# Splitting the experts' weights at other places of attention, and two square roots ahead of a rounding

### What is the reference?

```python
x = x + xattn(layernorm(x), ctx_768, ...)   # 16 heads of 64, 4096 keys: softmax(q k^T / 8) v, then Wo
x = x + attn(layernorm(x), ...)             # recurrence over 256 positions, 16 heads, out_w, then a norm
x = x + ffn(layernorm(x), ...)              # 8 experts, top 2 of them, and a shared expert
...
for e in range(E):                          # inside ffn, xs = xt * weights
    h = silu(einsum('tkd,hd->tkh', xs, w1[e]) + b1[e])
    x2 = einsum('tkh,dh->tkd', h, w2[e]) + b2[e]
    x3 = einsum('tkd,hd->tkh', xs, w3[e]) + b3[e]
    y = y + sum(x2 * x3 * mask[:, :, None], axis=1)
```

### Which lines change?

It has three parts.

1. **Places of the split.** A table `SPLIT_AT` takes the place of `PIECE_HI` and `PIECE_LO`. The pieces that SP loads in a quad at its calls 0, 1 and 2 are now split at places 4, 9 and 12 (they were at 3, 6 and 10), and the piece of call 3 at place 0 of the next quad (it was at place 14 of its own). SP's wait ahead of call 3 is for the scores of place 12, one later than it was. The number of splits, loads and stores is the same.
2. **ACT in the expert part.** `hidden` is cut in two: the silus, and `hidden_hi`, the rounding. The first root of the second half's norms now stands between the silus and the rounding of step 5, and the second root right behind that rounding, ahead of step 6 (it stood behind step 6's rounding).
3. **Where small tiles lie.** The tiles of the choice of experts (`lg`, `cand`, `sc2`, `hot`, `mx`, `sm`, `wm`) are now parts of `seq`, a tile whose content has been used by then. Their instructions are the same.

```diff
+        lg, cand, sc2, hot = [seq[:, HR * E * i:HR * E * (i + 1)].rearrange("p (r e) -> p r e", e=E) for i in range(4)]
...
-        PIECE_HI, PIECE_LO = {3: 0, 6: 1, 10: 2, 14: 3}, {3: 0, 6: 1, 10: 2, 14: 3}
+        SPLIT_AT = {0: -1, 4: 0, 9: 1, 12: 2}
+
+        def piece_at(it, t):
+            n = first_piece(it) + SPLIT_AT[t] if t in SPLIT_AT else -1
+            return n if it >= 1 and 0 <= n < PIECES else None
...
-                sp.wait_ge(s_ps, 2 * (it * PER + 12))
+                sp.wait_ge(s_ps, 2 * (it * PER + 13))
                 next_piece(it, 3)
...
-                    if t in PIECE_HI and piece_number(it, PIECE_HI[t]) is not None:
-                        act.wait_ge(piece_in, 16 * (piece_number(it, PIECE_HI[t]) + 1))
+                    if piece_at(it, t) is not None:
+                        act.wait_ge(piece_in, 16 * (piece_at(it, t) + 1))
                         act.activation(piece_hi[:, :], piece[:, :], ACT.Copy).then_inc(piece_hi_done, 1)
...
             hidden(5)
             root_of(nbb, 1, st_b[2])
+            hidden_hi(5)
+            root_of(nc4, 1, st_c[2])
             hidden(6)
-            root_of(nc4, 1, st_c[2])
+            hidden_hi(6)
...
-                    if t in PIECE_LO and piece_number(it, PIECE_LO[t]) is not None:
-                        pool.wait_ge(piece_hi_done, piece_number(it, PIECE_LO[t]) + 1)
+                    if piece_at(it, t) is not None:
+                        pool.wait_ge(piece_hi_done, piece_at(it, t) + 1)
```

More of the change, by code:

```diff
@@ L64, in program @@
         selv = qm[:, 0:4, :].rearrange("p a n -> p (a n)").rearrange("p (e c) -> p e c", e=16)
-        last_slot, wTs0, zs, lg, cand, sc2, hot, mx, sm, wm = room(
-            ("last_slot", [P, 2, 6, DM], F32R), ("wTs0", [P, 2, 2, W], F32R), ("zs", [P, 2, W], F32),
-            *[(x, [P, HR, E], F32) for x in ("lg", "cand", "sc2", "hot")], ("mx", [P, HR], F32), ("sm", [P, HR], F32), ("wm", [P, HR, 2 * E], F32))
+        last_slot, wTs0, zs = room(("last_slot", [P, 2, 6, DM], F32R), ("wTs0", [P, 2, 2, W], F32R), ("zs", [P, 2, W], F32))
+        lg, cand, sc2, hot = [seq[:, HR * E * i:HR * E * (i + 1)].rearrange("p (r e) -> p r e", e=E) for i in range(4)]
+        mx, sm = seq[:, 128:128 + HR], seq[:, 128 + HR:128 + 2 * HR]
+        wm = seq[:, 256:256 + 2 * HR * E].rearrange("p (r e) -> p r e", e=2 * E)
         *_, wT1, wTs1, yacc1 = room(("spare", [P, 60 * 256], F32), ("wT1", [P, 2, W], F32), ("wTs1", [P, 2, 2, W], F32R), ("yacc1", [P, 2, W], F32))
@@ L240, in program @@
         first_piece = lambda it: PIECE_PLACES * (it - 1)
-        PIECE_HI, PIECE_LO = {3: 0, 6: 1, 10: 2, 14: 3}, {3: 0, 6: 1, 10: 2, 14: 3}
-        def piece_number(it, place):
-            n = first_piece(it) + place
-            return n if it >= 1 and n < PIECES else None
+        SPLIT_AT = {0: -1, 4: 0, 9: 1, 12: 2}
+        def piece_at(it, t):
+            n = first_piece(it) + SPLIT_AT[t] if t in SPLIT_AT else -1
+            return n if it >= 1 and 0 <= n < PIECES else None
         OPS = [(1, 0)] + [op for X in range(NX) for op in ((3, X), (1, X + 1), (2, X)) if op[1] < NX]
@@ L1114, in hidden, with hidden_hi @@
                     act.activation(hT[:, X % 2, m, :], hT[:, X % 2, m, :], ACT.Silu, bias=be[:, expert_of(X), 0, m:m + 1]).then_inc(h_ready, 1)
+            def hidden_hi(X):
                 for m in range(2):
@@ L1292, in _ @@
                 hidden(X)
+                hidden_hi(X)
             copy_y(3)
@@ L1303, in _ @@
             hidden(7)
+            hidden_hi(7)
             shared_silu(1, 2)
```

### What did one profiled run look like?

How to read it: one execution, slowest core, us unless ns; L and a number is a source line. 1 busy time by engine, 2 the same in 40 slices (tenths; PEclk the granted TensorE clock), 3 DMA queues, 4 the chain that set the end, 5 groups by cost and what they waited for, 6 DMA issues and landing times.

```text
span 2127.0 us, 48136 instructions
## 1 busy us (share of the span) xinstructions
PE 2007.3 (94%) x19790; PEld 1521.8 (72%) x19790; DVE 1548.7 (73%) x1998; ACT 1252.0 (59%) x1640; POOL 1469.5 (69%) x742
## 2 busy tenths in 40 slices
PE   6999999999999998999999999999999988779798
PEld 5777777777777776777777777777777754337577
DVE  6677777777677776777777777777777757888756
ACT  5666666666666675766676767666666663022322
POOL 3777777777777776777777767777777745645435
PEclk9999999999999999999999999999999999789899
DMA  6301021211111112101010131010100020304334
GB/s 176 82 12 39 29 58 43 76 31 41 31 41 31 41 38 78 51 21 51 21 51 22 48 88 51 22 51 19 29 14 19 4 81 1 120 1 163 124 136 142
DMA packets 67351, 115.80 MB, mean 54 GB/s; under 512 B 9504, under 2 KB 49952, under 8 KB 64704
## 3 DMA queue, kind: packets, MB, share of 16 engines
q1 hardware_dynamic: 67136, 112.73, 17.9%
HBM read 95.07 MB, written 17.63 MB: 53 GB/s over the span
## 4 chain that ended last, share of the span: by engine, by line
PE 76%; DVE 12%; issue 5%; DMA 2%; POOL 2%; ACT 1%; SPq 1%; POOLq 0%; ACTq 0%; DVEq 0%
PE ps L518 18%; PE ps L510 16%; PE ps L484 12%; PE ps L473 10%; PE ps L502 6%; PE ps L687 5%; DVE amx L1337 4%; DVE Otn L1359 2%; PE ps L464 1%; DMA we_split<-piece 1%; DVE V L1322 1%; PE ps L533 1%; POOL qm L1816 1%; PE ps L670 1%; PE ps L568 1%
## 5 line engine op out<-in xcount | busy, mean ns | idle before, releaser
L1879 POOL TENSOR_TENSOR acc<-acc,PR 128x1024 f32<-128x1024 f32 x472 | 1132.0, 2398 | 328.7 <-ACT PR L1200 290.3
L1337 DVE TENSOR_REDUCE amx<-ps 128x2 f32<-128x1024 f32 x512 | 623.0, 1218 | 223.4 <-PE ps L502 218.1
L1200 ACT ACTIVATE PR<-ps 128x1024 f32<-128x1024 f32 x512 | 518.8, 1019 | 200.1 <-PE ps L510 200.1
L518 PE MATMUL ps<-PR,V 128*64 128x256 f32 x4096 | 501.4, 387 | 0.4 <-ACT PR L1200 0.3
L518 PEld LDWEIGHTS ps<-PR,V 128*64 128x64 f32 x4096 | 272.2, 137 | 167.9 <-issue 31.9
L1058 ACT ACTIVATE ps<-NM 128x1024 f32<-128x1024 f32 x231 | 236.3, 1025 | 183.6 <-DVE V L1322 167.6
L510 PE MATMUL ps<-qh,KH 64*128 64x256 f32 x2048 | 312.1, 297 | 28.9 <-ACT ps L1058 28.6
L484 PE MATMUL ps<-wv,C 64*128 64x256 f32 x4608 | 320.5, 284 | 1.2
L484 PEld LDWEIGHTS ps<-wv,C 64*128 64x128 f32 x4608 | 310.7, 190 | 12.0 <-issue 4.3
L473 PE MATMUL ps<-C,wk 64*128 64x512 f32 x2304 | 306.6, 393 | 2.7 <-DVE wk L1611 1.6
L510 PE MATMUL ps<-ql,KH 64*128 64x256 f32 x2048 | 295.0, 280 | 0.0
(11 more groups left out here) (186 smaller groups left out, 1964.4 us busy)
## 6 DMA issues: line engine op xcount, KB each, us to landing
we<-we_split SPq DMA_DIRECT2D x12, 1536.0 KB, 7.3
wk<-wk_split SPq DMA_DIRECT2D x60, 192.0 KB, 3.3
wv<-wv_split SPq DMA_DIRECT2D x30, 384.0 KB, 5.1
bc<-wm_rows SPq DMA_DIRECT2D x32, 256.0 KB, 4.3
craw<-in_ctx SPq DMA_DIRECT2D x28, 256.0 KB, 3.8
piece<-in_we SPq DMA_DIRECT2D x48, 128.0 KB, 2.1
we_split<-piece_hi SPq DMA_DIRECT2D x48, 128.0 KB, 2.1
we_split<-piece SPq DMA_DIRECT2D x48, 128.0 KB, 2.9
```

What stands on the lines that cost most here:

```text
L518: mm = pe.matmul(psO[half(h), :], V[:, c * KT + 2 * hf + k, hd * DH:hd * DH + DH], PR[:, slot, h, k, :], start=(first and hf == 0 and k == ...
L1200: act.activation(PR[:, pr_slot(t, hf), :, :, :].rearrange("p h k n -> p (h k n)"), ps[:, bank:bank + 2, :].rearrange("p h n -> p (h n)"), ...
L1337: dve.tensor_reduce(amx[:, :, t, c], first_max(n) if pair == 0 else psG, AX.X, ALU.max).then_inc(g_max, 1)
L1879: pool.tensor_tensor(flat(acc[:, :, :, :]), flat(acc[:, :, :, :]), flat(PR[:, pr_slot(t, hf), :, :, :]), ALU.add).then_inc(acc_done, 1)
```

### What were the times without the change?

| | |
|---|---|
| median of 3 runs | 2123.47 us (2119.86 to 2131.11) |
| profiled execution, device time | 2128.82 us |
| span of the profiled execution | 2127.0 us |
| busy: PE, PEld, DVE | 94%, 72%, 73% |
| busy: ACT, POOL | 59%, 69% |
| attention, first exponent of quad 0 to last exponent of quad 15 | 59.7 to 1791.8 us |

### Faster or slower?

The kernel now needs 1.5% less time.

The change takes the time from 2121.72 us (median of 4 runs) to **2090.48 us** (4 runs, 2089.51 to 2092.04). The ratio is 0.9845, with a 95% interval of 0.9814 to 0.9875: faster by 1.2 to 1.9%. The forecast was 2093 us. The profiled execution took 2092.04 us with a span of 2090.2 us, so the two profiled spans differ by 36.8 us. The medians differ by 31.2: the profiled execution of before stood 7.1 us above its median here, that of after 1.6.

What follows compares the result with a forecast made beforehand. PE, busy for 94% of the span, was taken to set the pace. Terms -37.5 + 0 + 6.0 - 1.5 = -33.0 gave 2095.8 us from the profiled execution or 2090.5 from the median; forecast 2093, range 2082 to 2106.

Steps and rivals of the forecast that it cites:

- The waits that go: Quads 1 to 12: no split waits for its piece any more, and the slow stretches go too; -37.5 us.
- the 1.5 us left for the rounding of the context: Quads 2, 3, 6, 7, 10, 11: estimated ACT and DVE work that stays, taken off the ceiling.
- the ceiling of 39.0 us: Quads 1 to 12: their time over twelve times 104.75 us, the most that removing the waits could gain.
- The splits at their new places: Places 0, 4, 9, 12: splits and POOL's subtractions fit into waits or spare time; 0, or 15 us if cover fails.
- SP's queue: Quads 3, 7, 11: SP passes POOL's subtraction, context lands late, ACT waits; 2.0 us each, +6.0, bounds 0 and 9.
- The rival that POOL keeps ahead: Place 0: POOL's subtraction goes before DVE's, queue term +2, time 2089 us; chance 0.15.
- The roots: Expert part: DVE's 3.6 us of root waits go, but its rows meet POOL; -1.5 us, bounds -4 and +1.
- A new wait that slows the clock: Place 3 of quads 3, 7, 11: PE stands still, slow stretch follows, at most 9 us: 2102 us; chance 0.14.
- the work was hidden: Piece waits: PE is 94% busy, so they might have no price; 2123 us; chance 0.04.
- the split comes ahead of its piece: Place 0 of 12 quads: piece lands late, ACT stands; slower from 2.8 us each, 2141 us at 4; chance 0.03.

Runs made afterwards that it cites:

- the long waits alone: Changed kernel, but only the piece of call 3 moves, to place 0; the others stay at 3, 6 and 10, roots new: 2108.74 us, ratio 0.9917.
- the context's loads first: Changed kernel, but in quads 3, 7 and 11 SP issues the context's loads before it waits for POOL's subtraction: 2091.68 us, ratio 0.9838.
- the control: The changed kernel measured again, beside later kernels on the same chip: 2092.55 us, ratio 0.9845.
- the split alone: Changed kernel with ACT's roots in the old order, splits at the new places: 2094.51 us, ratio 0.9845.
- POOL holding back with new and with old roots: Changed kernel, but POOL delays expert-part work until DVE's rows are done: 2085.80 us, ratio 0.9815; same with old root order: 2090.30 us, ratio 0.9836.
- the roots alone: Changed kernel with the splits at their old places, roots in the new order: 2123.92 us, ratio 0.9989.
- the rest between the additions: Changed kernel, but at place 0 POOL subtracts the piece between its two additions, ahead of DVE's subtraction of the context: 2089.87 us, ratio 0.9844.

### Why the prediction came out right, and where its sum did not

**The waits that go: -37.5, measured about -35.8.** The mechanism was right. Quads 1, 4 and 5 take 104.75, 104.76 and 104.77 us, as quads 13 and 14 do. The two halves of the price, the wait and the slow stretch behind it, went together; the kernel with the long waits alone showed it for quads 2, 6 and 10. The step that was too small is the 1.5 us left for the rounding of the context. With the context's loads first, where no wait is left, quads 1 to 12 take 1260.2 us, 3.2 over twelve times 104.75: some 0.75 us in each of quads 3, 7 and 11 and 0.25 in each of 2, 6 and 10. So of the ceiling of 39.0 us 35.8 were to be had.

**The splits at their new places: 0.** Right as far as the quads show: those without a context are within 0.1 us of quads 13 and 14, which have no splits.

**SP's queue: +6.0, measured +2.35 in the profile after and +3.1 in the control.** The chain was right (POOL held by DVE, SP behind POOL, ACT behind SP), the size was not. The step that failed is the store's. Its 3.67 us were read at the old place, where SP had just issued a load of `wq`, 0.63 us ahead of the first store, that landed 4.1 us after its issue, with the stores out:

```profile
382.91 0.58 SPq L276 DMA_DIRECT2D wq<-in_wq  x1
```

There the step takes 2.06 to 3.73 us in the eleven quads 2 to 12, and 3.33 to 3.67 in quads 3, 7 and 11. At the new place no load has been issued for some 6 us or more, and the step takes 1.82 to 1.91 us in eight of the eleven quads, 3, 7 and 11 among them. That the load made the difference fits this, but no run shows it by itself, and it isn't all: with the stores at the new place (six executions: the change twice, the split alone, the long waits alone, and POOL holding back with new and with old roots) quads 7 and 11 have 1.82 to 1.84 us every time, while quad 3 has 1.84 once and 3.3 to 3.9 five times. Why quad 3 differs is open. A smaller error went the other way: the last part of the context took 4.9 us to land in quad 3, where the forecast had 4.1 at most. The lateness reaches the end of the quad but for about 0.3 us: 1.3 us late in quad 3 after, 0.98 over.

The Trainium skill, page "SBUF — State Buffer", section "Who interferes with whom", has it that issue order decides which of DVE and GpSimd is held up. The trace agrees at this place in both orders: POOL behind DVE takes 2.26 us for what takes it 0.74 ahead, and DVE takes 2.71 or 3.30 us when it begins during an addition of POOL, for what takes it 1.76 alone. The rival that POOL keeps ahead did not come.

**The roots: -1.5, measured -0.5 to PE's next product and -1.1 to the end of the span.** The forecast saw that the rows would meet POOL and counted a loss of 2.1 of 3.6 us; it was 3.1. It expected the first rows to end 0.4 us earlier: they end 6.7 us behind the statistics instead of 6.9, so 0.2. The second rows, which it only named, lost the more: 6.01 instead of 4.17 us, 1.84 of the 2.0 that the second wait gave. That the cause is POOL and not the roots themselves is shown by the two kernels in which POOL holds back. The rest of the 1.1 comes behind PE's product. From the statistics to the end of the span both executions with the old order (before, the split alone) take 139.4 us. With the new order the change, the control and the context first take 138.3, the roots alone and the long waits alone 137.1, and the rest between the additions 136.2, 0.9 us of that ahead of the product, with L1418 at 5.12. So a gain near the forecast came, but only 0.5 us of it can be traced to DVE's waits; the part behind the product differs between executions, as the clock does (last section).

**The sum.** From the profile -35.8 + 2.35 - 1.1 = -34.6, where -33.0 was forecast; the rest of the 36.8 is about 2.8 of stretches that the change does not touch (the start, and between the last exponent and the statistics), less 0.7 in quads 13 to 15. Two terms erred against each other: the waits gave 1.7 us less, the queue cost 3.6 less. That the time came within 3 us of the forecast is in part luck, as the medians differ by 31.2 us in the first measurement and by 33.0 in the control's, and the profiled spans by 36.8.

**The rivals.** A new wait that slows the clock did not come in either execution of the change. It came in two other kernels, in quad 3 (last section), where it cost some 1.5 us, so its chance of 0.14 was not idle. Neither that the work was hidden nor that the split comes ahead of its piece was seen.

### What carries over to other kernels?

Price a wait by the distance between equal places of the loop, not by its own length: here 39.5 us of waits had cost 35.8, with a slow stretch behind the long ones, while a wait of 2.26 us that began before another wait had ended cost 1.0. Before an instruction on DVE is moved forward, look at what POOL does at its new time: the same roots brought PE's next product forward by 0.5 us beside POOL and by 3.9 with POOL held back. And a duration that depends on transfers should be read where as much else is under way as will be at its new place: reading the store's step at the old place in all three quads would have given 3.33 to 3.67 us again.

### What did the runs show of the hardware?

**The same idle time was followed by a slow clock in one run and not in another.** In the control and in the kernel where POOL holds back, ACT waits 3.30 us for the context in quad 3 and PE then stands idle 1.96 us ahead of its next products. Windows of 5 us behind it, in the kernel where POOL holds back and then in the control:

```profile
392.00:397.00 5.00, 4.42 (x30) 4.17 (x32) 3.47 (x4) 3.01 (x4) 3.40 (x2) 0.66 0.38 98
```

```profile
391.00:396.00 5.00, 4.57 (x50) 4.05 (x52) 4.79 (x6) 3.86 (x6) 3.55 (x2) 1.00 0.31 88
```

At a granted clock of 0.66, part of the time at the lower level (1.2 GHz), quad 3 took 109.1 us; at 1.00 it took 107.5. With the long waits alone PE stood idle 1.90 us at the same place, and the slow stretch came too (quad 3 took 109.7); with the split alone it stood 1.97 us, and none came (107.5). Why it comes in the one and not the other is open.

**Behind the second norm the clock was granted differently to the same instructions.** Windows of 12 us from about PE's transposes on, in the change, with the roots alone, and with POOL holding back:

```profile
1970.00:1982.00 12.00, 9.12 (x36) 7.12 (x36) 6.80 (x7) 3.65 (x6) 4.09 (x4) 0.57 0.22 94
```

```profile
2006.50:2018.50 12.00, 9.11 (x39) 6.73 (x40) 8.01 (x8) 3.66 (x6) 4.49 (x4) 0.72 0.24 102
```

```profile
1968.50:1980.50 12.00, 11.16 (x53) 8.06 (x54) 6.12 (x14) 7.13 (x12) 5.90 (x5) 1.00 0.36 131
```

The first two have the same order of instructions there and differ by 0.15 of a clock, and by 1.5 us to the end of the span (115.6 and 114.1). So half a microsecond of a root's move can't be told from this by times alone. In the third no slow stretch comes at all, and the span ends 113.2 us after the product: of the 8.9 us that this kernel gains behind the statistics, 6.5 lie ahead of the product, with DVE's shorter rows, and 2.4 behind it, where the clock stayed up.
